# A Mamba-style block with expert-choice experts: the scan, the experts and the output in one block

### What does this kernel compute?

```python
xn = layernorm(x)
# recurrent path
xs = silu(causal_conv(xn @ Wx.T)); z = xn @ Wz.T
b, c, dt = xs @ Wb.T, xs @ Wc.T, softplus(xs @ Wdt.T + b_dt)     # 8 heads of 64
# per token: state = exp(dt*a)*state + dt*b (x) xs ; y = c . state
y = ssd_scan(...) + d_param * xs
yn = (y - mean) / sqrt(var + eps) * gn_w + gn_b                  # mean, var over all tokens of a batch, by head
s = (yn * silu(z)) @ Wout.T
# 8 experts, each picks its 1024 best tokens; experts share up weights in pairs
idx = top_k(softmax(xn @ Wr + br).T, 1024)
mid = silu(xn[idx] @ W_up + b_up); out = mid @ W_down + b_down
ffn = zeros.at[idx].add(gate * out)
result = x + s * silu(ffn)
```

### Which lines change?

All stages are put into one block, without the meeting of the engines between them. The experts' buffers are laid over the scan's, and the output's over the experts', by hand: each first writer waits on the semaphores of the last readers of what lay there. From chunk 57 on the scan's instruction streams hold parts of the experts' stage: the load of the up weights (chunk 57), the gathers of passes 0 and 1 (chunks 58 and 59) and of pass 2 (chunk 61), the load of the first down weights and the high and low parts of the up weights (chunk 60, the low part on GpSimd), the turning and splitting of the tokens of passes 0 and 1 (chunks 60 and 61), and the first five up slices of pass 0 (one in chunk 61, two in each of 62 and 63). The moments of the group norm are reduced on VectorE behind pass 0, and applied in pass 1. In the last passes the output's first token blocks are loaded and turned, y of blocks 0 and 1 is loaded once its place is free, and VectorE instead of GpSimd norms those two. The output's loop over blocks is written out, where it was a hardware loop over pairs. Two GpSimd steps of a chunk, the list values and the low part of x, change places.

```diff
-            phase_scan(nc, s, t, block, sems)
...
-        phase_experts(nc, s, t, ins["wup"], ins["bup"], ins["wdn"], ins["wout"], ins["wz"])
-        phase_output(nc, s, t, x_blk, outs["out"].rearrange("b (i c p) d -> (b i) p c d", c=CH, p=P))
+            scan_buffers(nc, s, t, scan)
+            scan.close()
+            shared.close()
+            x = expert_parts(nc, s, t, later, sems, ins)
+            later.close()
+            o = output_parts(nc, s, t, last, sems, x)
+            last.close()
+            phase_scan(nc, s, t, block, sems, x)
+            phase_experts(nc, s, t, block, sems, x, o, ins)
+            phase_output(nc, s, t, block, sems, x, o, x_blk,
+                         outs["out"].rearrange("b (i c p) d -> (b i) p c d", c=CH, p=P))
@@ phase_scan: VectorE, SyncE, GpSimd, ScalarE @@
+    LAST = (NB - 1) * CH
...
+        for g in range(NT):
+            chunk(g)
+            if LAST <= g < LAST + 2:
+                x.token_lo(dve, g - LAST)
...
-            for p in range(2):
-                sp.wait_ge(y_stored[p], 16 * (NB // 2))
+            if g == LAST - 3:
+                x.load_up(sp, 0)
+            elif g == LAST:
+                x.load_down(sp, 0)
...
+            if LAST - 2 <= g < LAST:
+                x.gather(pool, *x.passes[g - LAST + 2])
+            elif g == LAST:
+                x.split_up_lo(pool, nc.gpsimd, 0)
+            elif g == LAST + 1:
+                x.gather(pool, *x.passes[2])
...
+            if LAST <= g < LAST + 2:
+                x.token_hi(act, g - LAST)
+            if g == LAST:
+                x.split_up_hi(act, 0)
@@ phase_scan: TensorE @@
             if b + 1 < NB:
                 project(b + 1, c, 0)
+            elif c < 2:
+                x.turn(pe, c)
+            else:
+                x.up(pe, 0, 0, range(2 * c - 3, 2 * c - 2))
...
             if b + 1 < NB:
                 project(b + 1, c, 1)
+            elif c:
+                x.up(pe, 0, 0, range(2 * c - 2, 2 * c - 1))
@@ expert_parts @@
+    def gather(pool, u, e, h):
+        q = u % NG
+        if u == 0:
+            pool.wait_ge(t.lists_read, 16)
+            pool.wait_ge(t.gates_stored, 16)
+            pool.wait_ge(t.x_turned, CH * (s.NB - 2))
+            pool.wait_ge(t.dx_ready, s.NB - 2)
+        elif u == 1:
+            pool.wait_ge(t.c_ready, MT * (s.NB - 2))
+        elif u == 2:
+            pool.wait_ge(t.x_turned, CH * (s.NB - 1))
+            pool.wait_ge(t.dx_ready, s.NB - 1)
+        else:
+            pool.wait_ge(turned, KT * (u - NG + 1))
+            pool.wait_ge(gate_copied, u - NG + 1)
...
+    def token_lo(dve, u):
+        for k in range(KT):
+            dve.wait_ge(xg_hi_ready, KT * u + k + 1)
+            nc.vector.tensor_tensor(xg_lo[u % 2][:, k, :], ps_t(u)[k][:, :], xg_hi[u % 2][:, k, :].bitcast(F32),
+                                    ALU.subtract).then_inc(xg_lo_ready, 1)
+    def turn(pe, u):
+        q = u % NG
+        pe.wait_ge(gathered[q], 16 * HC * (u // NG + 1))
+        for k in range(KT):
+            if u:
+                pe.wait_ge(xg_lo_ready, KT * (u - 1) + k + 1)
+            for c in range(HC):
+                mm = pe.transpose(ps_t(u)[k][:, c * P:(c + 1) * P], xg[q][:, c, k * P:(k + 1) * P], t.ident)
+            mm.then_inc(turned, 1)
+    def up(pe, u, e, slices=range(FT)):
+        q, w = u % 2, (e // GS) % 2
+        if slices[0] == 0:
+            pe.wait_ge(xg_lo_ready, KT * (u + 1))
+            pe.wait_ge(up_lo_ready, e // GS + 1)
+        for f in slices:
+            n = u * FT + f
+            if n == 0:
+                pe.wait_ge(t.lists_read, 16)
+            elif n == 1:
+                pe.wait_ge(xg_lo_ready, 2 * KT)
+            elif n >= 3:
+                pe.wait_ge(mid_ready, n - 2)
+            i = 0
+            for k in range(KT):
+                for wgt, a in ((up_hi[w], xg_hi[q]), (up_lo[w], xg_hi[q]), (up_hi[w], xg_lo[q])):
+                    mm = pe.matmul(ps_u[n % 3][:, :], wgt[:, k, f * P:(f + 1) * P], a[:, k, :],
+                                   start=(i == 0), stop=(i == 3 * KT - 1))
+                    i += 1
+            mm.then_inc(up_mm, 1)
@@ phase_experts: VectorE @@
+        dve.wait_ge(t.y_ready, s.NT)
+        for m in range(MT):
+            v.bn_stats(t.ystat[:, NB - 1, m, :], t.y_last[:, m, :]).then_inc(t.stat_done, 1)
+        gate(0)
+        gate(1)
+        for u, e, h in passes:
+            for f in range(FT):
+                middle(u, f)
+            if u == 0:
+                dve.wait_ge(t.stat_done, MT * NB)
+                norm_moments()
+                dve.wait_ge(t.zero_stored, 16 * NB)
+                split_down(0)
+                continue
+            if u < last:
+                x.token_lo(dve, u + 1)
+            else:
+                o.xn_lo(dve, 0)
+            if u == 1:
+                norm_affine()
+            for c in range(HC):
+                weigh(u - 1, c)
+                if c == 0 and h == NH - 1 and e + 1 < E:
+                    split_down(e + 1)
+                if c == 1 and (u + 2) % (GS * NH) == 0 and u < last - 1:
+                    x.split_up_lo(dve, v, (u + 2) // (GS * NH))
+            if u == 1:
+                norm_affine_end()
+            if u < last:
+                gate(u + 1)
+            if u == len(passes) // 2:
+                split_out()
+        o.group_norm(dve, v, 0)
+        o.xn_lo(dve, 1)
+        for c in range(HC):
+            weigh(last, c)
+        o.group_norm(dve, v, 1)
@@ phase_experts: TensorE @@
+        x.up(pe, 0, 0, range(FIRST, FT))
+        for u, e, h in passes[1:]:
+            x.up(pe, u, e)
+            if u < last:
+                x.turn(pe, u + 1)
+            else:
+                o.turn(pe, 0)
+            if u == 1:
+                pe.wait_ge(vec, steps["moments"])
+                pe.wait_ge(t.y_ready, s.NT)
+                pe.matmul(ps_m[:, 0:2 * B * MT], t.headavg, moments[:, :, :, :].rearrange("p k a m -> p (k a m)"),
+                          start=True, stop=True).then_inc(mom_ready, 1)
+            down(u - 1, passes[u - 1][1])
+        o.turn(pe, 1)
+        down(*passes[-1][0:2])
@@ phase_output: SyncE @@
+        sp.wait_ge(x.up_lo_ready, s.E // s.GS)
+        for b in range(2):
+            load_xn(b)
+        for q in range(2):
+            sp.wait_ge(t.y_stored[q], 16 * (NB // 2))
+        sp.wait_ge(x.turned, KT * (NU - 2))
+        sp.wait_ge(x.gate_copied, NU - 2)
+        load_y(1)
+        sp.wait_ge(x.dn_mm, HC * (NU - 2))
+        load_y(0)
+        sp.wait_ge(x.dn_mm, HC * (NU - 1))
+        sp.wait_ge(x.mid_lo_ready, FT * NU)
+        for k in range(2):
+            sp.wait_ge(x.added[k], 16 * HC * NU // 2)
+        for b in range(2):
+            load_late(b)
+        for b in range(NB):
+            if b == 0:
+                reload_early(2)
+            if b + 3 < NB:
+                reload_early(b + 3)
+            store(b)
+            if b + 2 < NB:
+                load_late(b + 2)
+        for p in range(2):
+            sp.wait_ge(out_stored[p], 16 * (NB // 2))
@@ phase_output: TensorE (the other engines likewise) @@
-            turn(0, 0, 0)
-            turn(1, 1, 0)
-            project_z(0, 0)
-            run(pe, body)
...
+        project_z(0)
+        for b in range(NB):
+            p = b % 2
+            if b + 1 < NB:
+                project_z(b + 1)
+            if b + 2 < NB:
+                o.turn(pe, b + 2)
+            pe.wait_ge(lo_ready, MT * (b + 1))
+            if b == 0:
+                pe.wait_ge(x.out_ready, HC * NU)
...
```

More of the change, by code:

```diff
@@ L1 @@
+import math
 from contextlib import ExitStack
@@ L18 @@
 EPS = 1e-5
-PRE = 2
 C_ID, C_TRI, C_ONES, C_RSUM, C_RTRI, C_IOTA, C_HEAD, C_TAU, C_PIDX, C_LO, C_BIT = (
@@ L663, in phase_front, with scan_buffers, phase_scan @@
         t.front_steps, t.front_vec, t.front_sca, t.rowsT = steps, vec, sca, rowsT
-def phase_scan(nc, s, t, block, sems):
+def scan_buffers(nc, s, t, ctx):
+    whole, heads, rows = [P, s.MT, BLK], [P, s.H, P], [P, s.MT, P]
+    own = [("yb1", whole), ("x2_2", whole), ("bT1", whole)] + [(f"spare{i}", [P, s.SEG]) for i in range(4)]
+    own += [("yb0", whole), ("cT1", whole), ("cum_row2", heads)]
+    own += [(f"ecum_row{i}", rows) for i in range(2)] + [(f"decay{i}", heads) for i in range(2)]
+    own += [("mix", heads), ("x_dt", [P, s.INNER]), ("b_w", [P, s.INNER]), ("c_dec", rows),
+            ("state", [P, s.MT, s.HD]), ("zero", [P, 1, s.D]), ("chosen", [P, s.SEG])]
+    own += [("part", [P, 3]), ("kept", [P, 3]), ("met", [P, 1]), ("lim", [P, 1]), ("lim2", [P, 1]),
+            ("counts", [P, 4]), ("lists", [P, 2, 2, 2, 32]), ("idx_f", [P, 2, 2, 32])]
+    whole_numbers = [("tries", [P, BITS // 2, 3]), ("thr", [P, 1]), ("delta", [P, 1]), ("cand", [P, 3])]
+    t.own = {n: ctx.enter_context(nc.sbuf_tensor(n, shape, F32)) for n, shape in own}
+    t.own.update({n: ctx.enter_context(nc.sbuf_tensor(n, shape, I32)) for n, shape in whole_numbers})
```

(194 more changed lines are left out.)

1803 lines of the change are left out of this document (777 added, 1026 removed).

### Where does the old version spend its time?

The page is one execution under the profiler, slowest core; times in us unless marked ns, Lnnn a source line. Parts: engine busy times, 40 slices in busy tenths (PEclk is TensorE's granted clock), DMA queues, the critical chain, the costliest instruction groups (busy, mean ns, idle before and its releaser), DMA issues. The chain is left out here.

```text
span 1380.5 us, 27081 instructions
## 1 busy us (share of the span) xinstructions
PE 1297.9 (94%) x10300; PEld 1084.3 (79%) x10300; DVE 930.4 (67%) x1802; ACT 639.0 (46%) x1302; POOL 786.1 (57%) x693
## 2 busy tenths in 40 slices
PE   6889999999999999999999998489999998799998
PEld 4556778888888887788878887378999997699997
DVE  7878777777675565556655666577677763577875
ACT  5889984334433334343334333243334331455553
POOL 3777955334443556656566633426666655577664
PEclk9999999999999999999999999799999999899999
DMA  8564448434435434444443343545454434688884
GB/s 263 170 241 153 166 170 198 146 131 134 150 116 167 142 134 131 139 130 147 137 159 118 117 137 100 185 109 111 89 109 89 64 50 46 229 274 259 266 265 154
DMA packets 145799, 210.46 MB, mean 152 GB/s; under 512 B 18321, under 2 KB 124433, under 8 KB 137361
## 3 DMA queue, kind: packets, MB, share of 16 engines
q1 hardware_dynamic: 132096, 191.67, 42.8%
q0 software_dynamic: 12288, 17.05, 7.6%
q10 hardware_dynamic: 1296, 0.15, 0.1%
HBM read 140.93 MB, written 67.90 MB: 151 GB/s over the span
## 5 line engine op out<-in xcount | busy, mean ns | idle before, releaser
L893 DVE TENSOR_TENSOR yb<-ps,yb 128x512 f32<-128x512 f32 x64 | 44.2, 691 | 199.4 <-PE ps L1217 196.6
L1471 POOL DMA_INDIRECT ffn_dram<-ob,idx x64 | 109.9, 1717 | 99.2 <-DVE ob L1356 84.2
L1069 ACT ACTIVATE decay<-tap,ncum 128x128 f32<-128x128 f32 x344 | 105.3, 389 | 78.1 <-POOL tap L988 73.7
L1521 ACT ACTIVATE mid<-ps,b_up 128x512 f32<-128x512 f32 x96 | 66.0, 688 | 161.6 <-PE ps L1560 161.6
L1005 POOL TENSOR_TENSOR c_dec<-cT,ecum_row 128x512 f32<-128x512 f32 x64 | 82.5, 1289 | 98.3 <-PE ps L1217 86.7
L1017 POOL TENSOR_SCALAR yb<-x,dcol 128x512 f32<-128x512 f32 x64 | 45.6, 714 | 133.9 <-DMA y_dram<-yb 78.3
L1734 POOL TENSOR_SCALAR yc<-yc,gn_scale,gn_shift 128x512 f32<-128x512 f32 x64 | 93.7, 1477 | 32.2 <-DMA yc<-y_dram 32.2
L1063 ACT ACTIVATE cT<-ps 128x512 f32<-128x512 f32 x60 | 35.8, 597 | 146.0 <-PE ps L1098 146.0
L479 POOL TENSOR_TENSOR acc<-acc,tap 128x512 f32<-128x512 f32 x64 | 82.0, 1285 | 36.4 <-DVE acc L227 35.6
L994 POOL TENSOR_TENSOR x_lo<-x,x_hi 128x512 fp32r<-128x512 f32 x56 | 77.4, 1382 | 41.9 <-ACT x_hi L1055 39.9
L1098 PE MATMUL ps<-x_hi,w_hi_c 128*128 128x512 f32 x240 | 99.8, 416 | 0.0
(11 more groups left out here) (293 smaller groups left out, 4089.9 us busy)
## 6 DMA issues: line engine op xcount, KB each, us to landing
tap<-cum_dram SPq DMA_DIRECT2D x43, 512.0 KB, 5.0
x_dram<-x SPq DMA_DIRECT2D x16, 1024.0 KB, 5.4
x<-x_dram SPq DMA_DIRECT2D x16, 1024.0 KB, 5.7
ecum_row<-ecum_dram SPq DMA_DIRECT2D x128, 128.0 KB, 3.1
y_dram<-yb SPq DMA_DIRECT2D x16, 1024.0 KB, 7.2
yc<-y_dram SPq DMA_DIRECT2D x16, 1024.0 KB, 5.7
cum_row<-cum_dram SPq DMA_DIRECT2D x21, 512.0 KB, 5.1
ring<-in_x SPq DMA_DIRECT2D x16, 512.0 KB, 8.3
```

The costliest lines, as they stand in the source:

```text
L1069: n = nc.scalar.activation(decay[g % 2][:, (h % 2) * MT + h // 2, :], cum_row[g % NR][:, h, :], ACT.Exp, bias=t.ncum[:, g, h:h + 1])
L1471: pool.indirect_dma_start(out=t.ffn_dram, out_offset=bass.IndirectOffsetOnAxis(ap=t.idx[:, e, h * HC + c:h * HC + c + 1], axis=0), in_=ob[ ...
L1521: nc.scalar.activation(mid[n % 3][:, :], ps_u[n % 3][:, 0:HALF], ACT.Silu, bias=b_up[(e // GS) % 2][:, f:f + 1]).then_inc(mid_ready, 1)
```

### How fast was the old version?

| | |
|---|---|
| median of 3 runs | 1384.37 us (1382.15 to 1385.86) |
| profiled execution | 1382.31 us, span 1380.5 us |
| TensorE busy | 1297.9 us (94%) |
| VectorE, ScalarE, GpSimd busy | 930.4, 639.0, 786.1 us |
| mean granted clock of TensorE | 0.982 of full speed |
| TensorE busy from 840 to 900 us | 34.1 of 60 us |
| TensorE busy from 1165 to 1200 us | 21.5 of 35 us |
| TensorE busy from 926 to 1160, and from 1200 to 1360 us | nearly all of it |

### What was predicted before the run?

TensorE, busy 94% of the span, was taken to set the time, with the change acting on two seams: 1384.4 less 20 (56 - 5 - 31) and 14 gives 1350 us, range 1338 to 1364 us.

### Did it help?

The edit saved 2.3% of the run time.

The changed kernel takes 1352.55 us (median of 4 runs, 1350.25 to 1352.65) where the kernel before takes 1383.26 us; the ratio is 0.9772, with a 95% interval from 0.9752 to 0.9792. The span of the profiled execution falls from 1380.5 to 1350.8 us.

The account below looks back on a forecast made before the run.

Parts of the forecast that it names:

- the two seams: Scan end to pass 2, and down product to first output product: TensorE waits there; gains of 20 and 14 us.
- the sum: Whole kernel: 1384.4 us less 20 at the first seam and 14 at the second gives 1350 us.
- The time from the scan's end to pass 2 falls from 56 to 31 us.: First seam: pass 2 starts about 31 us after the scan instead of about 56; with 5 us charged, gain 20 us.
- the 3 and 5 forecast: First seam: TensorE gets two parts of the first down product in between and stops for about 3 and 5 us.
- The terms that the prediction wrote down for VectorE: First seam: statistics 2.5 us, six slices of 1.1, moments 4.3, down split 2.3, pass 1 slices, tokens and affine about 9.
- The second seam gains 14 us.: Down product to first output product, 31.1 us before: two z projections and a turn remain, the turn waiting 15 to 18 us in.
- The last four chunks cost 5 us more for the work put between their short steps.: End of the scan: a charge of 5 us for inserted work, taken off the first seam's gain.
- the way to end slower: Scan's chunks: GpSimd's gathers (5 us a pass) and up split hold them up, eating both gains: about 1392 us; slower 0.02.
- five up slices and two turns: First seam: gathers, weights and five up slices of pass 0 are behind TensorE when the scan ends.
- The output blocks stay at 11.8 us.: Output stage: the blocks stay bound by TensorE at 11.8 us each.

### Why the prediction came true, and which of its steps did not

The prediction was 1350 us and the measured time is 1352.55 us, inside the range. The main cause is as forecast: the two seams, at which TensorE had stood for gathers, weights and loads, became shorter, by 24.3 us behind the scan and by 14.2 us ahead of the output. But that the sum came out so close is luck: a loss in the scan's last chunks that was 9 us too small in it met a gain of 10 us in the scan's body that was not in it at all.

- **"The time from the scan's end to pass 2 falls from 56 to 31 us."** Right: 56.1 to 31.9 us in the traces. VectorE limits most of this stretch, as predicted (busy for 27.75 of 31.9 us), and TensorE's two stops are 3.78 and 4.07 us, for the 3 and 5 forecast. The terms that the prediction wrote down for VectorE add up to 24.7 us, and the other 6 were not named. In the trace VectorE's list takes 25.3 us, to 896.3; the last 6.6 us are TensorE's own, the two remaining parts of the down product, at a granted clock of 0.54.
- **"The second seam gains 14 us."** Right: 31.1 to 16.9 us. The turn did wait for token block 2, which was loaded behind the last scatters (a stop of 4.14 us). With the output's first loads, turns and norms put back behind the last pass, but still in one block, the seam was 28.6 us and the kernel took 1361.76 us: the overlap makes 11.7 us of the gain. What the missing meeting of the engines gives by itself no run isolates.
- **"The last four chunks cost 5 us more for the work put between their short steps."** This step failed by its size, for it left out the gathers. From the first product of chunk 59 to the scan's end, a stretch called the tail here, the time grew from 36.9 to 50.7 us, by 13.8. With plain transfers from SyncE in place of GpSimd's twelve gathers the tail was 41.5 us and the kernel took 1343.89 us, so the gathers cost 9.1 us. With the turns and up slices taken out of the chunks and the gathers left in, it was 46.1 us: this work costs 4.6 us, about the 5 charged. In the changed kernel four gathers hold GpSimd for 5 us, the causal mask of the next chunk starts only behind them, VectorE's addition of y too, and TensorE stops for 1.63 and 2.08 us and then gets a clock of 0.50 for 4 us; with plain transfers it is 1.00 throughout. The number of packets is not the reason, for the plain transfers took 1728 for the same bytes that the gathers moved in 576. The prediction had named this as the way to end slower and had then left it out of the sum.
- **The turns and up slices done early are worth nothing here.** The sum took it for granted that five up slices and two turns, done in the chunks, would bring pass 2 nearer. With this work put behind the scan the kernel took 1351.27 us, which is the changed kernel's 1352.55 within the scatter. The tail got 4.6 us shorter and the seam 3.5 longer; VectorE, which limits the seam, had nothing less to do in it. What pays is the prefetch: with the gathers, the first weights and their split put behind the scan too, the kernel took 1363.49 us, 12.2 more, and scan end to pass 2 was 55.6 us again without any meeting of the engines. Part of the 12.2 is the order that this kernel has behind the scan: the gathers of pass 1 wait there on GpSimd behind the up split, and TensorE stops 8.48 us for them. On the other side its first gather started 5 us earlier than with the meeting, so neither the prefetch nor the meeting has a price of its own from it.
- **The scan's body was left out of the sum.** It got 10 us shorter. Two GpSimd steps of a chunk changed places, the list values now being ahead of the low part of x. Before, GpSimd was late in one of four of the chunks that build the lists, and TensorE then stood, in chunk 25, 1.22 us for list values behind a 1.29 us step that nobody needed yet. That exchange alone in the kernel before gave 1373.89 us for 1382.18, and taking it out of the changed kernel cost the same 8.3 us. The diff had it in plain sight, and the chunks of 11 to 12 us were there in the trace before.
- **"The output blocks stay at 11.8 us."** Missed by a little: they take 12.04 us after, and the stretch from the first output product to the end is 5.4 us longer. TensorE is busy from the first output product to its last, so no wait makes it. Some 3.6 us of the 5.4 are its slower pace, 0.9 lie in the first block, which starts at half clock, and 0.9 behind TensorE's last product. All kernels here with the written-out loop have this, and the two with the hardware loop do not. Whether the loop or the new places of the buffers do it was not tried.

In round numbers of the profiled spans (1380.5 to 1350.8 us): the exchange gives 8.4 of the 29.7 us. The other 21.3 are 24.2 and 14.0 at the two seams and 1.4 at the start, less 12.2 in the tail (against the 38.4 us of the kernel before with the exchange alone), 5.4 in the output and 0.6 in the passes.

### What carries over to other kernels?

Taking away the meeting of the engines does not shorten a seam by itself: here it stayed at 55.6 us until the gathers and weights of the next stage were issued ahead of it. Compute done ahead gained nothing where another engine had the longer list behind the seam, so count every engine's work there, not only TensorE's. Price what is put into a latency-bound stretch on the engine that issues it; twelve gathers on an engine that each step passes through, 5 us for each four, cost 9.1 us, and all turns and matmuls put in beside them 4.6. In a diff of a thousand lines look for the small changes of order in the loops that run long: two exchanged lines made 8.3 of 31 us.

### What did the runs show of the hardware?

- VectorE's addition of y waited on past the end of its product while GpSimd issued gathers: the product ended at about 820.4 us, the addition began at 822.76, right behind the four gathers, and in the next chunk it was 832.4 and 835.51, 0.95 us behind them. The profile calls the releaser "remote", so it found no event of an engine that ended the wait. With plain transfers the waits end with TensorE's product, 3.7 to 4.0 us after the instruction before. In chunk 61 (gathers from 846.43 to 851.22 us) VectorE ran instructions with operands in PSUM and SBUF throughout. What holds the wait is open, and so is whether it lengthens the chunk, for the late mask ends at the same time on its own path.
- Scaling the state, an operation on VectorE with both inputs in SBUF, depends on what GpSimd does beside it. Timeline of VectorE after:

```profile
812.88 0.41 DVE L904 TENSOR_TENSOR state<-state,dec 128x256 f32<-128x256 f32 x1
823.37 2.00 DVE L904 TENSOR_TENSOR state<-state,dec 128x256 f32<-128x256 f32 x1
```

  It takes 0.41 us with GpSimd idle and 2.00 us while GpSimd makes the causal mask and then the decayed C (822.72 to 825.07 us); it ends 0.30 us behind them. Beside the decayed C alone it took 1.14 and 1.52 us (from 836.12 and 845.05), and ended 0.27 and 0.29 us behind it. The Trainium skill, in "SBUF — State Buffer", section "SBUF: two separate sides", says that the port pair that the two engines share is an exclusive lock, which a VectorE operation with two SBUF inputs and a GpSimd operation that reads SBUF cannot hold together; the times of the ends agree with that.
- The output product's 256-column matmuls start 0.114 us apart in the kernel with the hardware loop and 0.119 us apart in the changed one (means over one block's product, near 1250 us in both traces), at the same granted clock of 1.00. The cause is open.
